# A state-space block and a ternary FFN on one core: new orders for all engines, other PSUM banks, waits per block, and rebuilt ends

## Chip, cores and metric

One core of a Trainium2 chip runs the whole program. The metric is the device time of one execution in microseconds (us).

## What is computed

Sixteen sequences of 512 rows of 128 numbers. The program is two residual blocks, each with a layer norm ahead and behind:

```
x = x + layernorm(attn(layernorm(x)))
x = x + layernorm(ffn(layernorm(x)))

attn(x): xn = layernorm(x) * w + b;  x_ssm, z = split(xn @ W_in)
         xc = silu(causal_conv4(x_ssm) + conv_b)
         dt_low, B, C = split(xc @ W_x);  delta = softplus(dt_low @ W_dt + b_dt)
         h[t] = exp(delta[t] * A) * h[t-1] + delta[t] * B[t] * xc[t]   (16 states per channel, 256 channels)
         y = (sum over states of h * C + xc * D) * silu(z);  returns x + y @ W_out
ffn(x):  h = silu(x @ w1 * s1) * (x @ w2 * s2);  h = gelu(h @ h1 * hs1);  h = gelu(h @ h2 * hs2);  returns h @ w3 * s3
```

w1, w2, h1, h2, w3 hold only -1, 0 and 1.

## The kernel before, in words

One batch is one sequence. Its recurrence is cut into 16 units: unit k takes one half of the 256 channels (k // 8) and two states (k % 8), as tiles of 128 x 1024. For each unit, ScalarE writes two decays, exp(delta * A), into one of two PSUM rings (`decays`, L342); POOL writes the input, du * B, into one of six slots of `state` (`inputs`, L627); VectorE scans decay and input in place (`scans`, L809) and multiplies by C into the slot (`products`, L820); TensorE adds the product, turned, into `y_ps` (`units`, L1010). B and C rows are computed by TensorE, stored to DRAM (`store_rows`) and loaded back spread over all partitions: `b_wide` eight loads a batch, `c_wide` sixteen into two slots, all from SP's queue.

Every engine has a list of its own, `step(s)`, written out by hand, and the engines meet by counting semaphores alone. A step is the recurrence of batch s. Into the same step are woven works of other batches: of s+2 the first norm, of s+1 the way from the norm to delta and du (convolution as four shifted matmuls, `x_conv_silus`, `copy_x_dbl`, `softplus_*`, `take_series`, `deltas`, `delta_u`), of s-1 the end of the recurrence, `project_out`, two norms and the FFN's first layers, of s-2 and s-3 the FFN's other layers and the result. So `all_steps` runs steps -2 to 18: steps 6 to 13 in a hardware loop of pairs (`Fori`), the others written out. A batch begins on VectorE with `cut_decays`, a memset of two columns of delta (L900), which releases the decays.

Norms: VectorE takes `bn_stats` of four row blocks, POOL makes mean and variance from them by seven small works (`moments`), then one power for 1/sqrt (`root`; `pre_root` makes two nested norms at once, with 15 small works), and POOL or ScalarE applies them to rows (`both_norms` writes xh, `outer_norm` writes xl, `o1_normed`, `x2_normed`, `finish`).

FFN: w1, w2 and h2 and their rows are split into an upper and a lower part (fp32r), and each product is a sum of two matmuls (three if the weights' lower parts aren't all zero, which VectorE and TensorE find out at the start: `weights_lower`, `lower_largest`); h1 and w3 are plain fp32. Upper parts are ScalarE copies (`upper_rows`, `first_gelus_upper`), lower parts differences: `lower_rows` (VectorE) and `lower_first_gelus` (POOL). `second_layer`, `third_layer` and `last_layer` first wait for all four blocks of 128 hidden rows (`h0_ready`, `g1hi_ready` with `lo_ready`, `g2_ready`), then issue all their matmuls. All results outside y and the rings go through three PSUM banks, `work[0]` to `work[2]`; a constant per kind of work says which (L167 to L170), and `freed` names the reader that must be done before.

ScalarE holds one function table at a time. `exp_table` loads the table of exp and log by hand behind each silu or gelu group, in every step; the loads of the silu and gelu tables stand ahead of the first work that needs them. 

At the start, eleven early loads go out from SP (x first), fifteen others from ScalarE's queue; TensorE waits for all early ones, for the shifted convolution weights (L995) and for skip_diag (L998) before its first work.

The waiting lines the prediction rests on:

```
1238 pe.wait_ge(early_loaded, EARLY)
1239 pe.wait_ge(setup_done, SETUP)
1240 pe.wait_ge(conv_ready, 1 + DC)
1170 pe.wait_ge(g1hi_ready, (b + 1) * HC)
1171 pe.wait_ge(lo_ready, (b + 1) * HC)
 898 dve.wait_ge(du_ready, s.i + ahead + 1)
```

## Time and profile before

| what | us |
|---|---|
| median of three runs (lowest, highest) | 1245.25 (1243.65, 1246.58) |
| the profiled execution's own time | 1247.31 |
| its span, first to last instruction | 1245.3 |
| busy: VectorE (DVE) | 1075.9 |
| busy: ScalarE (ACT) | 1057.9 |
| busy: TensorE (PE), matmuls | 1041.1 |
| busy: POOL | 1026.4 |

The times below count from the span's start. Busy time adds up instructions, which overlap by up to 0.1 us on one engine, so a wait is read from the starts and from the view of waits, not from what busy time leaves. Mean granted TensorE clock: 0.962.

### The profile page before, as it was taken

The numbers are of one execution on the slowest core, as the hardware profiler recorded it, in microseconds if no ns is written. First come the engines' busy times: TensorE is split into PE (matmuls) and PEld (weight loads), VectorE is DVE, ScalarE is ACT, GpSimd is POOL, SyncE is SP. The second block draws the span as 40 slices with busy tenths as digits, with TensorE's granted clock in tenths as the row PEclk, the third lists the DMA queues.
The fourth block names the chain that finished last, engine by engine and source line by source line (L and its number), as shares of the span: only waits on it lengthen the run. The fifth ranks groups of instructions, "written<-read, shape, count | busy, mean of one in ns | idle before, by whom it ended". The sixth has DMA issues, their size and how long they took to land.

```text
span 1245.3 us, 18497 instructions
## 1 busy us (share of the span) xinstructions
PE 1041.1 (84%) x4801; PEld 679.3 (55%) x4801; DVE 1075.9 (86%) x972; ACT 1057.9 (85%) x1433; POOL 1026.4 (82%) x1303
## 2 busy tenths in 40 slices
PE   2375899898989989798989989898989989877965
PEld 1144556565656556465656556565656647555533
DVE  0499999999999999999999999999999999999510
ACT  3676789999999998898989899898989899986765
POOL 4575889999999999889798979889798988888432
PEclk9786899999999999999999999999999999999987
DMA  4457474746556564647555474746565574743100
GB/s 139 179 186 232 145 253 141 239 150 228 176 193 210 170 229 157 237 152 224 163 193 199 168 234 150 238 145 217 174 195 195 162 242 146 247 142 139 59 0 18
DMA packets 84735, 219.91 MB, mean 177 GB/s; under 512 B 8945, under 2 KB 34225, under 8 KB 84401
## 3 DMA queue, kind: packets, MB, share of 16 engines
q1 hardware_dynamic: 82928, 216.01, 52.0%
q10 hardware_dynamic: 1728, 3.04, 0.7%
q8 instruction: 27, 0.44, 0.1%
q14 instruction: 52, 0.42, 0.1%
HBM read 213.77 MB, written 5.24 MB: 176 GB/s over the span
## 4 chain that ended last, share of the span: by engine, by line
PE 22%; issue 18%; ACT 18%; POOL 17%; DVE 16%; DMA 6%; SPq 1%; POOLq 1%; ACTq 0%; DVEq 0%
POOL state L627 9%; PE work L1027 8%; DVE ring L809 7%; ACT ring L342 5%; DVE state L820 4%; PE work L1053 4%; PE y L1010 4%; DMA x_in<-in_x 3%; ACT L330 3%; DMA c_wide<-bc_rows 3%; PE work L1105 2%; ACT L499 2%; ACT whole L499 1%; POOL x L724 1%; ACT L514 1%
## 5 line engine op out<-in xcount | busy, mean ns | idle before, releaser
L627 POOL TENSOR_TENSOR state<-du,b_wide 128x1024 f32<-128x1024 f32 x256 | 602.9, 2378 | 20.2 <-DVE du L893 12.5
L809 DVE TENSOR_TENSOR_SCAN ring<-ring,state 128x1024 f32<-128x1024 f32 x256 | 586.5, 2291 | 34.6 <-ACT ring L342 26.2
L342 ACT ACTIVATE ring<-delta,a_neg 128x512 f32<-128x512 f32 x512 | 334.0, 681 | 58.3 <-DVE state L820 48.7
L820 DVE TENSOR_TENSOR state<-ring,c_wide 128x1024 f32<-128x1024 f32 x256 | 311.3, 1216 | 10.5 <-DMA c_wide<-bc_rows 5.1
L1010 PE MATMUL y<-ident,state 128*128 128x128 f32 x2048 | 267.1, 279 | 24.0 <-DVE state L820 23.9
L1010 PEld LDWEIGHTS y<-ident,state 128*128 128x128 f32 x2048 | 239.3, 144 | 79.1 <-issue 35.2
L1027 PE MATMUL work<-hid_a,h 128*128 128x512 f32 x512 | 226.0, 595 | 17.1 <-ACT whole L514 16.9
L330 ACT ACT_TABLE_LOAD x131 | 168.1, 1283 | 19.4 <-DMA skip<-in_skip 17.1
L1027 PEld LDWEIGHTS work<-hid_a,h 128*128 128x128 f32 x512 | 94.8, 190 | 136.9 <-issue 136.5
L755 POOL TENSOR_TENSOR hid_b_lo<-whole,hid_b_hi 128x512 fp32r<-128x512 f32 x64 | 94.6, 1486 | 60.3 <-ACT hid_b_hi L525 28.6
L1105 PE MATMUL work<-xn_t,w_conv 128*128 128x512 f32 x256 | 120.3, 615 | 8.7 <-ACT xn_t L393 7.8
L1053 PE MATMUL work<-xf_hi,w_hi 128*128 128x512 f32 x128 | 61.0, 476 | 53.4 <-DVE xf_lo L867 24.3
L1053 PE MATMUL work<-hid_b_hi,h_hi 128*128 128x512 f32 x256 | 76.6, 422 | 6.7 <-issue 6.7
L1105 PEld LDWEIGHTS work<-xn_t,w_conv 128*128 128x128 f32 x256 | 48.9, 197 | 60.6 <-issue 50.8
L1053 PE MATMUL work<-hid_b_lo,h_hi 128*128 128x512 f32 x256 | 71.3, 401 | 0.0
L1053 PEld LDWEIGHTS work<-xf_hi,w_hi 128*128 128x128 f32 x128 | 25.3, 197 | 75.7 <-issue 52.1
L1027 PE MATMUL work<-hid_a,w 128*128 128x512 f32 x128 | 60.7, 618 | 1.7 <-ACT hid_a L535 1.7
L535 ACT ACTIVATE hid_a<-work,scales 128x512 f32<-128x512 f32 x64 | 43.9, 688 | 17.8 <-PE work L1053 16.6
L514 ACT ACTIVATE whole<-work,scales 128x512 f32<-128x512 f32 x64 | 43.7, 683 | 17.8 <-PE work L1027 17.5
L1053 PEld LDWEIGHTS work<-hid_b_lo,h_hi 128*128 128x128 f32 x256 | 49.1, 192 | 12.0
L1053 PEld LDWEIGHTS work<-hid_b_hi,h_hi 128*128 128x128 f32 x256 | 44.6, 193 | 15.7 <-issue 9.1
L1053 PE MATMUL work<-xf_lo,w_hi 128*128 128x512 f32 x128 | 52.7, 412 | 0.0
(127 smaller groups left out, 1487.3 us busy)
## 6 DMA issues: line engine op xcount, KB each, us to landing
c_wide<-bc_rows SPq DMA_DIRECT2D x256, 512.0 KB, 3.9
b_wide<-bc_rows SPq DMA_DIRECT2D x128, 512.0 KB, 5.1
x_in<-in_x SPq DMA_DIRECT2D x16, 256.0 KB, 4.3
x_res<-in_x SPq DMA_DIRECT2D x16, 256.0 KB, 2.8
out<-out_t SPq DMA_DIRECT2D x16, 256.0 KB, 2.5
state<-in_h ACTq DMA_DIRECT2D x1, 1024.0 KB, 5.5
h<-in_h ACTq DMA_DIRECT2D x1, 1024.0 KB, 10.9
bc_rows<-dbl SPq DMA_DIRECT2D x16, 64.0 KB, 1.6
```

The lines of the kernel that those rows point to most:

```text
L330: nc.scalar.preload_act_table_set("natural_log_exp_and_others")
L342: nc.scalar.activation(ring[k % RING][:, j, :], delta[:, s.slot(ahead), c, :], ACT.Exp, scale=a_neg[:, c, n:n + 1]).then_inc(decay_ready, 1)
L514: nc.scalar.activation(whole[:, o % 2, :], work[SECOND[o]][:, :], ACT.Gelu, scale=hs1[:, o:o + 1]).then_inc(g1_ready, 1)
L535: nc.scalar.activation(hid_a[:, o, :], work[THIRD[o]][:, :], ACT.Gelu, scale=hs2[:, o:o + 1]).then_inc(g2_ready, 1)
L627: nc.gpsimd.tensor_tensor(state[:, k % H_SLOTS, :, :], du[:, s.slot(ahead), c:c + 1, :].to_broadcast([P, B_GROUP, SEQ]), b_wide[:, g, :, : ...
L755: nc.gpsimd.tensor_tensor(hid_b_lo[:, o, :], whole[:, o % 2, :], hid_b_hi[:, o, :].bitcast(F32), ALU.subtract).then_inc(lo_ready, 1)
L809: nc.vector.tensor_tensor_scan(row, row, state[:, k % H_SLOTS, :, :].rearrange("p j t -> p (j t)"), 0.0, ALU.mult, ALU.add).then_inc(scan_ ...
L820: nc.vector.tensor_tensor(state[:, k % H_SLOTS, :, :], ring[k % RING][:, :, :], c_wide[:, k % C_SLOTS, :, :], ALU.mult).then_inc(prod_read ...
L1010: done = mm(y_ps[:, t, :], rows[:, t * P:(t + 1) * P], ident[:, :], is_transpose=True, start=False, stop=last, skip_group_check=True)
L1027: done = mm(bank[:, :], w[:, k, o * P:(o + 1) * P], rows[:, k, :], start=k == 0, stop=k == HC - 1)
L1053: done = mm(bank[:, :], w[name][:, k, o * P:(o + 1) * P], rows[:, k, :], start=part == 0 and k == 0, stop=part == len(parts) - 1 and k == ...
L1105: done = mm(work[CONV[c]][:, :], w_conv[:, k, c * P:(c + 1) * P], xn_t[:, k:k + SEQ], start=k == 0, stop=k == TAPS - 1)
```

## The change

It does six things. (1) Loads: identity, nw and nb go out from ScalarE, the convolution's weights behind x on SP, all large weights on SP behind those; each first user waits for its own group only. For batch 0 the first norm's moments come from `bn_aggr` on VectorE, and VectorE writes xh; the weights' lower parts are reduced ahead of the steps. (2) `pre_root` takes 12 small works where it took 15. (3) For the last batch (15) moments come from `bn_aggr`, and `add_x`, `x2_normed`, `add_x2` and `lower_first_gelus` are VectorE's. (4) `exp_table` is left out in steps that need no exp. (5) The first matmul group of the second and last layers, and of the third, waits block by block. (6) All five lists and the banks are new: among others the first norm's turn and xn_t are made one step earlier, unit 14's product and all result statistics move one step later.

In the lists below the added and unchanged lines stand (the removed ones are in the kernel above); indents are cut.

```diff
- ROOT_STEPS = {"pre": 15, "o1": 11, "x2": 10, "fin": 11}
+ MOMENT_STEPS = 7
+ ROOT_STEPS = {"pre": 12, "o1": 11, "x2": 10, "fin": 11}
...
-         NORMED, DBL, PROJECT, ROWS, LAST, RESULT = 0, 0, 1, 2, 1, 0
-         CONV, GATE, DELTA, GATED = (1, 0), (2, 2), (0, 2), (0, 1)
-         FIRST, FIRST2 = (2, 0, 1, 2), (1, 0, 0, 1)
-         SECOND, THIRD = (1, 2, 1, 2), (1, 0, 2, 0)
- 
+         NORMED, DBL, PROJECT, ROWS, LAST, RESULT = 1, 0, 1, 2, 0, 2
+         CONV, GATE, DELTA, GATED = (2, 0), (1, 1), (2, 1), (1, 0)
+         FIRST, FIRST2 = (2, 1, 2, 2), (0, 1, 0, 1)
+         SECOND, THIRD = (0, 2, 0, 2), (0, 1, 0, 1)
...
+ rows = [(ident[:, :], ident_d), (nw[:, :], norm_w), (nb[:, :], norm_b)]
+ conv = [(du[:, 0, :, :].rearrange("p c t -> p (c t)"), conv_w_d.partition_broadcast(P)), (du[:, 1, 0, 0:DI], w_ssm_d)]
+ early = [(w_z[:, :], w_z_d), (cb[:, :], conv_b), (w_x[:, :, :], w_x_d), (w_dt[:, :], w_dt_d), (bdt[:, :], b_dt),
           (skip[:, :], skip_d)]
...
+     c_groups(s, 0, range(0, 3))
      store_out(s, -3)
+     c_groups(s, 0, range(3, 6))
      load_residual(s, 0)
      c_groups(s, 0, [6])
      load_x(s, 2)
+     store_rows(s, 1)
      c_groups(s, 0, [7, 8])
      b_groups(s, 1, [0])
      c_groups(s, 0, [9])
+     b_groups(s, 1, [1, 2])
...
+     c_groups(s, 0, [14, 15])
  sp.dma_start(x_in[:, :, :], x_of[0, 0]).then_inc(x_loaded, 16)
+ for to, source in conv:
+     sp.dma_start(to, source).then_inc(conv_loaded, 16)
  for to, source in early:
      sp.dma_start(to, source).then_inc(early_loaded, 16)
+ sp.wait_ge(conv_loaded, CONV_IN)
+ stand(sp, sp_passed)
+ for to, source in weights:
+     sp.dma_start(to, source).then_inc(weights_loaded, 16)
+ for to, source in late:
+     sp.dma_start(to, source).then_inc(late_loaded, 16)
...
      decays(s, 0, [0, 1])
      second_gelus(s, -2, [0, 1])
+     exp_table(s, 0)
      decays(s, 0, [2, 3])
      gated_rows(s, -1, [1])
+     decays(s, 0, [4])
+     finish(s, -3)
+     decays(s, 0, range(5, 8))
      second_gelus(s, -2, [2, 3])
+     exp_table(s, 0)
+     decays(s, 0, [8, 9])
...
+     decays(s, 0, [14, 15])
      softplus_abs(s, 1, [0])
      softplus_relu(s, 1, [0])
      softplus_abs(s, 1, [1])
      softplus_exp(s, 1)
+     softplus_log(s, 1)
      decays(s, 0, [16])
      upper_rows(s, -1)
+     decays(s, 0, [17])
+     softplus_relu(s, 1, [1])
+     decays(s, 0, [18])
      result(s, -2)
+     decays(s, 0, [19])
      gates(s, -1, [0, 1])
+     softplus_tail(s, 1)
+     z_silus(s, 1, [1])
+     gates(s, -1, [2])
+     exp_table(s, 0)
      decays(s, 0, [20, 21])
      gates(s, -1, [3])
+     exp_table(s, 0)
      decays(s, 0, range(22, 26))
      first_gelus(s, -1, [0])
+     first_gelus_upper(s, -1, [0])
+     first_gelus(s, -1, [1])
+     exp_table(s, 0)
      decays(s, 0, [26])
+     gated_rows(s, 0, [0])
+     decays(s, 0, [27, 28])
      first_gelus_upper(s, -1, [1])
+     decays(s, 0, [29])
      first_gelus(s, -1, [2])
      first_gelus_upper(s, -1, [2])
      first_gelus(s, -1, [3])
      first_gelus_upper(s, -1, [3])
+     exp_table(s, 0)
      decays(s, 0, [30, 31])
+     normed_rows(s, 2)
+ for to, source in rows:
+     act.dma_start(to, source).then_inc(rows_loaded, 16)
+ act.wait_ge(rows_loaded, ROWS_IN)
...
+ if aggregated:
+     pool.wait_ge(aggr_done[norm], TT)
+     wait(pool, done, base)
+     pool.sem_inc(done, MOMENT_STEPS)
+ else:
...
+ less = moments("pre", b, first(s, ahead))
+ nc.gpsimd.tensor_scalar(vn[:, :], mv["pre"][:, :, 1], 1.0 + EPS, EPS * EPS, ALU.mult, ALU.add).then_inc(done, 1)
+ nc.gpsimd.tensor_scalar(nmean[:, :], mv["pre"][:, :, 0], 0.0, less, ALU.add, ALU.mult).then_inc(done, 1)
+ pool.wait_ge(done, base + 9)
+ nc.gpsimd.tensor_tensor(r2[:, :], vn[:, :], mhalf[:, :], ALU.pow).then_inc(done, 1)
  nc.gpsimd.tensor_tensor(rstd["pre"][:, :], ve["pre"][:, :], mhalf[:, :], ALU.pow).then_inc(done, 1)
...
+ inputs(s, 0, [0, 1])
+ root(s, -3, "fin", yn_ready)
+ inputs(s, 0, [2, 3])
  add_x2(s, -3)
+ inputs(s, 0, [4])
  root(s, -1, "o1", o1n_ready)
+ inputs(s, 0, [5])
+ outer_norm(s, 1)
  add_x(s, -1)
+ inputs(s, 0, [6, 7])
  root(s, -1, "x2", xf_ready)
  x2_normed(s, -1)
+ inputs(s, 0, range(8, 13))
  pre_root(s, 2)
+ inputs(s, 0, [13, 14])
+ both_norms(s, 2)
  inputs(s, 0, [15])
+ lower_first_gelus(s, -1, range(0, 4))
...
+     if aggregated:
+         for t in range(TT):
+             dve.wait_ge(stats_done[norm], b * TT + t + 1)
+             stand(dve, dve_passed)
+             nc.vector.bn_aggr(mv[norm][:, t, :], bn[norm][:, t, :]).then_inc(aggr_done[norm], 1)
+ def both_norms(s, ahead):
+     b = s.i + ahead
+     dve.wait_ge(rstd_done["pre"], b * ROOT_STEPS["pre"] + 11)
+     stand(dve, dve_passed)
+     for t in range(TT):
+         nc.vector.tensor_scalar(xh[:, t, :], x_in[:, t, :], nmean[:, t:t + 1], r2[:, t:t + 1],
+                                 ALU.add, ALU.mult).then_inc(xh_ready, 1)
...
      lower_largest()
  cut_decays(s, 0)
+ products(s, -1, [14])
  scans(s, -1, [15])
+ result_stats(s, -3)
  products(s, -1, [15])
  scans(s, 0, [0])
  gate(s, -1, [1])
  products(s, 0, [0])
  scans(s, 0, [1])
  add_residual(s, -1)
+ add_x2(s, -3)
  products(s, 0, [1])
  scans(s, 0, [2])
+ o1_stats(s, -1)
  products(s, 0, [2])
  scans(s, 0, [3])
  products(s, 0, [3])
  scans(s, 0, [4])
  products(s, 0, [4])
+ add_x(s, -1)
  scans(s, 0, [5])
+ x2_stats(s, -1)
  products(s, 0, [5])
  scans(s, 0, [6])
  pre_stats(s, 2)
+ x2_normed(s, -1)
  products(s, 0, [6])
  scans(s, 0, [7])
+ products(s, 0, [7])
  lower_rows(s, -1)
  scans(s, 0, [8])
+ gate(s, 0, [0])
+ scans(s, 0, [9])
  gated_products(s, -1, [0])
  products(s, 0, [8])
+ take_series(s, 1)
  gated_products(s, -1, [1])
  products(s, 0, [9])
+ gated_products(s, -1, [2])
  scans(s, 0, [10])
+ gated_products(s, -1, [3])
  products(s, 0, [10])
+ scans(s, 0, [11, 12])
  products(s, 0, [11])
+ deltas(s, 1)
+ lower_first_gelus(s, -1, [0])
  products(s, 0, [12])
  scans(s, 0, [13])
+ lower_first_gelus(s, -1, [1])
+ delta_u(s, 1)
+ lower_first_gelus(s, -1, [2])
  products(s, 0, [13])
+ lower_first_gelus(s, -1, [3])
  scans(s, 0, [14])
...
  pre_stats(Step(0, 0), 0)
+ both_norms(Step(0, 0), 0)
+ dve.wait_ge(conv_loaded, CONV_IN)
...
+ dve.wait_ge(rows_loaded, ROWS_IN)
+ dve.wait_ge(early_loaded, EARLY)
+ stand(dve, dve_passed)
  for c in range(DC):
      nc.vector.tensor_scalar(skip_diag[:, c, :], ident[:, :], skip[:, c:c + 1], None, ALU.mult).then_inc(conv_ready, 1)
+ weights_lower()
...
+ def whole_layer(bank, w, rows, o, ready, b):
      for k in range(HC):
+         if o == 0:
+             pe.wait_ge(ready, b * HC + k + 1)
          done = mm(bank[:, :], w[:, k, o * P:(o + 1) * P], rows[:, k, :], start=k == 0, stop=k == HC - 1)
...
+ for k in range(count):
+     for semaphore, value in ready:
+         pe.wait_ge(semaphore, value + k)
+     for part, (w, rows) in enumerate(parts):
          done = mm(bank[:, :], w[name][:, k, o * P:(o + 1) * P], rows[:, k, :],
                    start=part == 0 and k == 0, stop=part == len(parts) - 1 and k == count - 1)
...
  b = s.i + ahead
- pe.wait_ge(g1hi_ready, (b + 1) * HC)
- pe.wait_ge(lo_ready, (b + 1) * HC)
  freed(s, *releases)
- layer(work[THIRD[o]], "h2", hid_b_hi, hid_b_lo, o).then_inc(l3_ready, 1)
+ ready = [(g1hi_ready, b * HC + 1), (lo_ready, b * HC + 1)] if o == 0 else []
+ layer(work[THIRD[o]], "h2", hid_b_hi, hid_b_lo, o, *ready).then_inc(l3_ready, 1)
...
+         third_layer(s, -2, 0, (g1_ready, -2, HC, 3))
+         units(s, -1, [13])
+         third_layer(s, -2, 1, (xn_ready, 1, 1, 1), (ygts_ready, -1, DC, 1), (h0_ready, -2, HC, 4))
+         units(s, -1, [14, 15])
+         gated_turn(s, -1, 1, (g2_ready, -2, HC, 1), (dbl_ready, 0, 1, 1))
          add_skip(s, 0, 0)
+         project_out(s, -1, (g2_ready, -2, HC, 2), (xn_ready, 1, 1, 1))
+         third_layer(s, -2, 2, (ygts_ready, -1, DC, 2), (g2_ready, -2, HC, 1))
+         third_layer(s, -2, 3, (o1_ready, -1, 1, 1), (g2_ready, -2, HC, 2))
          units(s, 0, [0])
+         w_in(s, 1, 0, (yn_ready, -3, TT, TT), (g1_ready, -2, HC, 4), (relu_ready, 0, DC, 1))
+         units(s, 0, [1])
+         w_in(s, 1, 1, (g2_ready, -2, HC, 3), (ygts_ready, -1, DC, 2), (dbl_ready, 0, 1, 1))
+         w_gate(s, 1, 0, (g2_ready, -2, HC, 4), (o1_ready, -1, 1, 1), (xn_ready, 1, 1, 1))
+         units(s, 0, [2])
          project_x(s, 1, (xconv_ready, 1, DC, 2))
+         units(s, 0, [3, 4])
+         w_delta(s, 1, 0, (xconv_ready, 1, DC, 1))
          w_delta(s, 1, 1, (zgate_ready, 1, 2, 1))
+         last_layer(s, -2, (dbl_ready, 1, 1, 1), (g2_ready, -2, HC, 3))
+         turn_rows(s, -1, (relu_ready, 1, DC, 1), (yn_ready, -3, TT, TT))
+         units(s, 0, range(5, 8))
          first_layer(s, -1, 0, (xfl_ready, -1, 1, 1))
+         first_layer_2(s, -1, 0, (yf_ready, -2, 1, 1), (dbl_ready, 1, 1, 1))
+         first_layer(s, -1, 1, (relu_ready, 1, DC, 2), (g2_ready, -2, HC, 4))
          add_skip(s, 0, 1)
+         w_gate(s, 1, 1, (sg_ready, -1, HC, 2), (relu_ready, 1, DC, 2))
+         first_layer(s, -1, 2, (sg_ready, -1, HC, 1))
+         first_layer_2(s, -1, 1, (zgate_ready, 1, 2, 2), (sg_ready, -1, HC, 2))
+         first_layer_2(s, -1, 2, (h0_ready, -1, HC, 1))
+         first_layer(s, -1, 3, (sg_ready, -1, HC, 3))
+         units(s, 0, [8])
+         first_layer_2(s, -1, 3, (h0_ready, -1, HC, 2))
+         second_layer(s, -1, 0, (h0_ready, -1, HC, 3))
+         second_layer(s, -1, 1, (sg_ready, -1, HC, 4))
+         units(s, 0, [9])
+         gated_turn(s, 0, 0, (h0_ready, -1, HC, 4), (zgate_ready, 1, 2, 2))
          second_layer(s, -1, 2, (g1_ready, -1, HC, 1))
          second_layer(s, -1, 3, (g1_ready, -1, HC, 2))
+         units(s, 0, [10])
+         turn_normed(s, 2, (ygts_ready, 0, DC, 1), (zgate_ready, 1, 2, 2))
          units(s, 0, [11])
+         turn_result(s, -2, (g1_ready, -1, HC, 4), (yn_ready, -3, TT, TT))
+         units(s, 0, [12])
      return step
+ pe.wait_ge(rows_loaded, ROWS_IN)
```

## Rows read from the trace of the kernel before

**Rows 1.** Busy us by stretch: length, PE, PEld, DVE, ACT, POOL, clock, DMA, GB/s

```profile
57.43:118.83 61.40, 36.97 (x168) 25.74 (x168) 56.06 (x41) 43.43 (x56) 41.06 (x38) 0.75 0.61 198
257.02:326.36 69.34, 62.95 (x300) 41.41 (x300) 67.08 (x62) 64.46 (x90) 65.43 (x82) 1.00 0.59 195
606.12:676.81 70.69, 63.39 (x303) 41.30 (x301) 66.60 (x61) 64.12 (x88) 62.52 (x82) 1.00 0.57 190
1099.00:1170.60 71.60, 57.52 (x288) 40.42 (x288) 65.48 (x56) 55.37 (x77) 56.05 (x60) 0.95 0.38 129
1170.60:1245.30 74.70, 48.01 (x153) 28.04 (x152) 8.63 (x24) 42.78 (x53) 21.63 (x54) 0.84 0.03 8
```

**Rows 2.** VectorE's waits, 606-677 (total, times, longest); last row 326-396

```profile
DVE ring L809 <- ACT ring L342: 2.3, 3, 1.3
DVE o L847 <- PE work L1080: 0.5, 1, 0.5
...
DVE ring L809 <- POOL state L627: 0.9, 2, 0.6
```

**Rows 3.** ScalarE in time (start, us): loop; last, written-out step

```profile
591.26 1.28 ACT L514 ACT_TABLE_LOAD   x1 [1.67 <-PE work L1027]
592.55 0.69 ACT L514 ACTIVATE whole<-work,scales 128x512 f32<-128x512 f32 x1
...
379.54 1.28 ACT L514 ACT_TABLE_LOAD   x1
```

**Rows 4.** VectorE in order of time, two scans and what follows

```profile
540.14 2.29 DVE L809 TENSOR_TENSOR_SCAN ring<-ring,state 128x1024 f32<-128x1024 f32 x1
542.34 0.68 DVE L832 TENSOR_TENSOR z_gate<-y,z_gate 128x512 f32<-128x512 f32 x1
...
549.44 2.29 DVE L809 TENSOR_TENSOR_SCAN ring<-ring,state 128x1024 f32<-128x1024 f32 x1
551.86 1.22 DVE L820 TENSOR_TENSOR state<-ring,c_wide 128x1024 f32<-128x1024 f32 x1
```

**Rows 5.** All engines in order of time, the start

```profile
4.00 0.87 DVE L798 BATCH_NORM_STATS2 bn_pre<-x_in 128x6 f32<-128x128 f32 x4 [3.07 <-DMA x_in<-in_x]
...
10.52 1.74 POOL L698 TENSOR_SCALAR xh<-x_in,small 128x128 f32<-128x128 f32 x4 [0.22 <-POOL small L692]
...
18.97 1.08 PE L1044 MATMUL work<-ident,xh 128*128 128x128 f32 x4 [18.97 <-DVE skip_diag L998]
...
24.18 0.78 ACT L393 ACTIVATE xn_t<-work,nb,nw 128x512 f32<-128x512 f32 x1
...
51.82 2.27 DVE L923 TENSOR_REDUCE lo_max<-h_lo 128x1 f32<-128x2048 f32 x1
...
57.43 0.06 DVE L900 MEMSET delta<- 128x2 f32 x1
```

**Rows 6.** All engines in order of time, the end

```profile
1174.85 2.02 PE L1080 MATMUL work<-w_out,yg_t 128*128 128x128 f32 x16 [0.78 <-ACT yg_t L353]
...
1183.78 1.26 POOL L724 TENSOR_TENSOR x<-o,x_res 128x512 f32<-128x512 f32 x1 [1.76 <-ACT o L358]
...
1189.43 1.75 POOL L735 TENSOR_SCALAR o<-x,small,rstd_x 128x128 f32<-128x128 f32 x4 [0.24 <-POOL small L669]
...
1193.01 0.69 DVE L867 TENSOR_TENSOR xf_lo<-work,xf_hi 128x512 fp32r<-128x512 f32 x1 [7.06 <-ACT xf_hi L486]
...
1201.70 13.97 PE L1027 MATMUL work<-hid_a,h 128*128 128x512 f32 x32 [0.17 <-DVE hid_a L911]
...
1218.54 2.05 PE L1053 MATMUL work<-hid_b_hi,h_hi 128*128 128x512 f32 x4 [2.88 <-issue]
...
1225.15 1.09 PE L1053 MATMUL work<-hid_b_hi,h_hi 128*128 128x512 f32 x4
...
1233.69 0.69 ACT L374 ACTIVATE yf<-work,s 128x512 f32<-128x512 f32 x1 [2.49 <-PE work L1027]
```

**Rows 7.** The line of deltas on VectorE: ns min/median/max

```profile
L885 DVE TENSOR_TENSOR delta<-delta,du x16: 1200/1969/2396, 49.1 to 1091.1; 128x1024 f32<-128x1024 f32 x16
```

279 lines of the change are left out of this document (104 added, 175 removed).

## The prediction

> **What bounds the kernel now.** I first cut the span at the sixteen memsets that open a batch on VectorE (the first one and the last product are in the rows) and read busy time by stage [rows 1]. The kernel is a start without scans (57.4 us), sixteen steps, and an end without scans (74.7 us). In the steps VectorE is busy for 66 to 67 us of 69 to 71; ScalarE, POOL and TensorE each for 61 to 65. So VectorE's own order is the bound and the other three leave it little air. In the end VectorE is busy for 8.6 of 74.7 us: there one batch's chain of small works, engine by engine, is the bound. Of 1245.3 us, 132.1 (57.4 + 74.7) are ends.
>
> Then I read what VectorE waits for in one step of the hardware loop [rows 2]: 2.3 us in three waits for ScalarE's decays, 0.5 for the projection, and some 0.6 in smaller ones, 3.4 in all; in a written-out step the largest group is 0.9 us for POOL's inputs, of about 2 in all. A step written out takes 69.3 us, one in the loop 70.7 [rows 1]. ScalarE's order in time shows a reason [rows 3]: in the loop the table load ahead of the first gelu stands behind the wait for the matmul (1.67 us idle, then 1.28 us of load), in a written step it runs before the matmul is done.
>
> The distance between starts on VectorE gives prices [rows 4]: a scan followed by another unit's work starts it 2.20 us later, a scan followed by its own product 2.42. A product directly behind its scan costs 0.22 us.
>
> **Terms of the sum.** They are made against the profiled execution, 1247.3 us (its span 1245.3 and 2.0 around it); the median of the runs is 1245.25, 2.1 lower, so 2.1 comes off at the end.
>
> **1. Start, to the first memset (57.43).** Now [rows 5] the input's statistics begin at 4.00, POOL's rows xh end at 12.26, but TensorE turns them only at 18.97, since it waits for all early loads and skip_diag; ScalarE writes xn_t at 24.18, after it has split the weights; delta_u ends at about 51.8, then VectorE reduces the weights' lower parts until 57.43. After the change the turn waits only for the identity and xh. Statistics 4.00 + 0.87; four bn_aggr, which no row shows: between 0.9 (the price of four bn_stats) and 2, I take 1.1, being the like operation on six numbers; POOL's four small works with one power about 1.9, from the same kind of works in the old root; xh on VectorE about 1.0 (POOL 1.74); turn 1.08; xn_t 0.78: that is 10.7, say 11.0 for xn_t's end against 24.96. From there to delta_u's end it was 26.9; the log now follows the exp without a table load between (1.28 less): 25.6, so 36.6. The reductions move ahead of this chain; of 5.6 us only lower_largest and the handshake with TensorE stay (0.8). I take 38.0: **-19.4**. Covers: the split of the weights now lies beside w_in, nearly 10 us of matmuls; if the weights, now queued on SP behind the convolution's loads, land later than about 17, x_conv waits for it. The eight b_wide loads now wait behind the next batch's x, that is behind outer_norm on POOL; they were 9 us ahead of need and stay some 5 ahead. If nothing landed before the old 17.1, w_in would start at 18.3 instead of 11.0: -12. Best case -21.
>
> **2. First step (61.4).** Less to do in it for the next batch (its norm has moved ahead), but TensorE comes cold, as before: 0, between -2 and +2.
>
> **3. The fourteen steps from 118.83 to 1099.00 (980.2 us, 70.0 each).** A loop step of 70.7 without its 3.4 us of waits is 67.3. Of five products directly behind their scans three remain (units 3, 4, 7): -0.4, so about 66.8 without waits. What waits does the new order leave? I laid its lists beside each other by the durations of the rows. ScalarE loses one table load of fifteen per step, 1.28, since gates 0 to 2, the tail and z share one. The decays stay a unit ahead, mostly with 0.2 to 1 us to spare. The first gelu's matmuls start per block as soon as the third product h0 stands, and the load ahead of that gelu finds them done, so the loop's loss of [rows 3] goes. POOL sheds four small works of the first norm. Late next, I find two: unit 8's input, behind the whole root and x2_normed on POOL, and unit 15's decays, behind two gelus with their copies and two table loads. Unknown is the sum of such waits: between 0 and the present 3.4; written-out steps have about 2. I take 1.5, nearer to them than to 0: 68.3 a step, 14 x -1.7 = **-24**, between -45 (no waits) and 0. Removing the load is worth something only as long as ScalarE's order ends last at unit 15.
>
> By the Trainium skill, "ScalarE: Activation LUTs", section "What ACT_TABLE_LOAD costs", a switch costs 2.66 us with its drain; terms 1 and 3 would each gain 1.4 us more, in term 3 per step at most. The trace disagrees: the gelu starts 1.29 us after its load started [rows 3].
>
> SP: three c_wide loads now go ahead of store_out, and c6 stands behind load_residual, which waits for add_x; two slots make each load due a product and a scan later, which that order keeps. I cost it at nothing; uncovered it is one landing, some 4 us, in a step. The new bn_aggr waits are in the ends alone, and TensorE's waits per block hold its queue only where the old single wait held it longer.
>
> **4. Last step to the last product (71.6).** In it VectorE has little of a next batch: 70, **-1.6** (0 to -4).
>
> **5. End (74.7).** Rows of the end are [rows 6]. project_out no longer stands behind a third layer: -0.9. The moments of two norms by bn_aggr instead of seven POOL works: -0.5 each. add_x on VectorE at the price of a like tensor_tensor there (0.69 for 1.26): -0.55. x2_normed on VectorE, 1.0 for 1.75: -0.75. So xf_lo ends 3.2 earlier after the last product. From its end (1193.70) to the second layers' start it was 8.0; without the reload of the silu table between gates 1 and 2, and with the first block not waiting for the fourth: 6.5. The second layers keep their 13.97. From their end (1215.67) to yf's start it was 18.0: TensorE idled 2.9 until the last lower part was there and then ran four matmuls in 2.05 instead of 1.09. By blocks, with lower parts on VectorE (0.69 for 1.26), the turn of the result (0.5) and the third layer's first three blocks fill the wait; third layer 0 ends some 2.6 after the second layers, three more at 1.9, last layer 3.5 with only its last block waiting, a little for the previous batch's finish on ScalarE: 12.3. That makes -7.2 in all from xf_lo to yf. Behind yf: moments -0.5, add_x2 on VectorE -0.55. Together **-11.4**; -6 if bn_aggr costs 0.5 each and TensorE still idles long enough to fall to its lower speed, -13 at best.
>
> Sum: -19.4 + 0 - 24 - 1.6 - 11.4 = -56.4, so 1190.9, and against the median **about 1190 us**.
>
> **Rivals.**
> A. The new order only moves the waits: VectorE waits as long as now at units 8 and 15, steps stay at 70.0. For it: only 0.4 us of VectorE's own time goes, and all four engines are above 87% in a step. Against it: the loads and waits above are real. 1190 + 24 = 1214.
> B. VectorE and POOL collide more. deltas took from 1.20 to 2.40 us [rows 7]; it now stands beside both_norms and the inputs on POOL, series beside an input. If all three such works take 2.40 (+3.6, less the 0.8 already in a step), steps become 71.1 and the whole 1190 + 14 x 2.8 = 1229. The Trainium skill, "SBUF — State Buffer", section "SBUF: two separate sides", says that VectorE and GpSimd take a shared port for a whole instruction and the other blocks. The spread of [rows 7] agrees with that; the old order shows it already, though, so the rise isn't sure.
> C. Slower. TensorE's third layer 1 stands in a bank that it gets only after ScalarE's normed_rows, now the very last work of ScalarE's step, behind unit 15's decays; units 14 and 15, the second gated turn, project_out and so VectorE's add_residual queue behind it. I see it some 3 us into a step and no wait. Each us later than add_residual's turn goes into the step; from 4 us per step on (14 x 4 = 56) the ends are eaten up: with 4.5, 1253.
> D. The start doesn't shorten, because loads set it: 1190 + 7 = 1197 at the bound; inside the range.
>
> **Chances.** Forecast, with D: 0.62 (1168 to 1206). A 0.26, B 0.07, C 0.05. Two tenths of a per cent, 2.5 us, is about what a measurement of this kernel can tell. Both A and B stay faster, so faster 0.94; slower 0.04 from C, 0.02 for C's edge in between. The range takes the forecast's bounds and A: 1168 to 1222.
>
> **What the changed profile would show.** First memset at 37 to 40, xn_t's first row ended by 12. Steps of 68.3, in the loop no longer than written out; VectorE's remaining waits at the scans of units 8 and 15; ACT_TABLE_LOAD fewer by over sixteen. From the last product to the span's end 63 us, the wait ahead of the third layer below 1 us and its matmuls at the short duration. Wrong would be: steps of 70 (A), the works of rows 7 all long (B), add_residual waiting for microseconds (C).

## The result and the profile after

The kernel after takes 1237.01 us in the median (1236.20 to 1238.37), the kernel before 1245.91 us beside it: ratio 0.9934, 95% interval 0.9919 to 0.9948. It is faster by 0.7%, but 47 us slower than forecast and above the range. The profiled execution took 1238.4 us, its span is 1236.5.

Busy time by stretch in the kernel after, cut as in [rows 1]: the first step, two loop steps, the last written-out step ahead of batch 15, the last step, the end.

```profile
39.30:99.24 59.94, 38.07 (x168) 27.56 (x168) 56.55 (x39) 43.55 (x57) 46.83 (x38) 0.76 0.66 226
240.60:311.60 71.00, 64.33 (x302) 42.10 (x301) 68.20 (x61) 62.92 (x88) 63.52 (x79) 0.98 0.57 190
526.66:598.35 71.69, 65.63 (x302) 42.69 (x301) 68.24 (x61) 62.93 (x88) 63.12 (x79) 0.95 0.54 188
1028.46:1104.62 76.16, 65.30 (x295) 42.99 (x294) 72.29 (x56) 62.84 (x88) 57.32 (x63) 0.93 0.53 175
1104.62:1174.99 70.37, 59.57 (x299) 43.35 (x297) 67.01 (x60) 56.61 (x78) 55.75 (x64) 0.93 0.38 129
1174.99:1236.50 61.51, 44.11 (x152) 26.21 (x152) 14.68 (x45) 22.99 (x40) 11.88 (x30) 0.90 0.05 14
```

Term by term against [rows 1, 5]:

| stage | before | after | difference | forecast |
|---|---|---|---|---|
| start to the first memset | 57.43 | 39.30 | -18.1 | -19.4 |
| first step | 61.40 | 59.94 | -1.5 | 0 |
| fourteen steps | 980.2 | 1005.4 | **+25.2** | **-24** |
| last step | 71.60 | 70.37 | -1.2 | -1.6 |
| end | 74.70 | 61.51 | -13.2 | -11.4 |

Four terms came within 2 us. The fourteen steps take 71.8 us each instead of 68.3. VectorE, the bound, is busy for 68.2 us in a loop step where [rows 1] has 66.6, and for 72.3 in the step of 76.16. It isn't idle more. These are its waits in the step from 526.66 (total, times, longest), to be held against [rows 2]:

```profile
DVE ring L840 <- ACT ring L361: 2.0, 2, 1.7
DVE bn_pre L815 <- DMA x_in<-in_x: 0.4, 1, 0.4
DVE state L851 <- DMA c_wide<-bc_rows: 0.4, 1, 0.4
DVE o L878 <- PE work L1170: 0.3, 1, 0.3
```

Together 3.1 us, hardly less than the 3.4 of before. What makes VectorE's own time longer stands in the groups of lines of its three works with two inputs in SBUF: series, deltas, delta_u (ns, shortest, median, longest of sixteen).

```profile
L906 DVE SCALAR_TENSOR_TENSOR du<-sp_u,du x16: 1351/3572/8149, 33.2 to 1074.3; 128x1024 f32<-128x1024 f32 x16
...
L916 DVE TENSOR_TENSOR delta<-delta,du x16: 1202/1206/2552, 34.6 to 1094.3; 128x1024 f32<-128x1024 f32 x16
...
L924 DVE TENSOR_TENSOR du<-delta,x_conv x16: 1206/1404/1709, 36.0 to 1099.7; 128x1024 f32<-128x1024 f32 x16
```

The series takes 3.57 us in the median for 1.2. VectorE and POOL in order of time show why, in a loop step and in the last written-out step:

```profile
562.65 11.71 POOL L647 TENSOR_TENSOR state<-du,b_wide 128x1024 f32<-128x1024 f32 x5
...
571.90 3.58 DVE L906 SCALAR_TENSOR_TENSOR du<-sp_u,du 128x1024 f32<-128x1024 f32 x1
574.30 1.24 POOL L662 TENSOR_TENSOR ve_pre<-bn_pre 128x4 f32<-128x4 f32 x1
575.40 0.74 DVE L984 SCALAR_TENSOR_TENSOR hid_a<-work,scales,whole 128x512 f32<-128x512 f32 x1
...
1067.40 13.99 POOL L647 TENSOR_TENSOR state<-du,b_wide 128x1024 f32<-128x1024 f32 x6
...
1074.32 8.15 DVE L906 SCALAR_TENSOR_TENSOR du<-sp_u,du 128x1024 f32<-128x1024 f32 x1
```

POOL issues inputs 8 to 12 back to back. The series begins beside them and ends 1.1 us after the fifth has ended (562.65 + 11.71 = 574.36 and 571.90 + 3.58 = 575.48); POOL's next small work, 0.2 us long elsewhere, takes 1.24 while the series runs. In the last written-out step no root follows, POOL goes on with inputs, and the series stands for 8.15 us, to 1.1 us behind the sixth. So a long bar on VectorE hides a wait here: the view of waits doesn't name it. How long the wait is hangs on where the series starts. In eleven of the fifteen steps it starts 0.12 to 0.14 us before POOL's running input ends, and POOL's next input still goes first: those are the 3.57 and the 8.15. In the other four it starts 0.6 to 2.3 us before that end and gets in right behind it (1.70 to 3.38 us). By the Trainium skill, "SBUF — State Buffer", section "SBUF: two separate sides", whichever of the two engines starts first holds the shared ports for its whole instruction, and the other blocks. The trace agrees with the block; but the 8.15 us span the starts of three more inputs, and VectorE did not get in between them.

The start and the end went nearly as forecast (all engines in order of time; [rows 5, 6] answer to them):

```profile
4.95 0.41 DVE L820 BATCH_NORM_AGGREGATE mv_pre<-bn_pre 128x2 f32<-128x6 f32 x4
...
11.34 0.78 ACT L412 ACTIVATE xn_t<-work,nb,nw 128x512 f32<-128x512 f32 x1
...
35.98 1.36 DVE L924 TENSOR_TENSOR du<-delta,x_conv 128x1024 f32<-128x1024 f32 x1
...
39.30 0.06 DVE L931 MEMSET delta<- 128x2 f32 x1
...
1193.24 0.69 DVE L898 TENSOR_TENSOR xf_lo<-work,xf_hi 128x512 fp32r<-128x512 f32 x1 [1.83 <-ACT xf_hi L507]
...
1200.05 14.00 PE L1113 MATMUL work<-hid_a,h 128*128 128x512 f32 x32
...
1226.56 0.69 ACT L393 ACTIVATE yf<-work,s 128x512 f32<-128x512 f32 x1 [2.82 <-PE work L1113]
```

From the last product, xf_lo ends 18.9 us later (23.1 before), the second layers start 6.1 after that (8.0), yf starts 12.5 after their end (18.0), and 9.9 us follow (11.6): -4.2, -1.9, -5.5, -1.7. TensorE idles 0.87 us ahead of the turn of the result and the third layer, as the prediction had it (below 1).

### The profile page after: what moved, and what is told of

It is laid out like the page before. It is cut to its first block and busy times, and to the rows that moved or that the text cites. A ratio compares the mean times of both kernels' runs of the same rounds, so it can differ in the third digit from the quotient of the medians.

```text
span 1236.5 us, 18358 instructions
## 1 busy us (share of the span) xinstructions
PE 1059.8 (86%) x4801; PEld 695.5 (56%) x4801; DVE 1111.3 (90%) x1002; ACT 1011.2 (82%) x1396; POOL 1009.2 (82%) x1213
## 5 line engine op out<-in xcount | busy, mean ns | idle before, releaser
L851 DVE TENSOR_TENSOR state<-ring,c_wide 128x1024 f32<-128x1024 f32 x256 | 310.5, 1213 | 10.1 <-DMA c_wide<-bc_rows 7.0
L1093 PEld LDWEIGHTS y<-ident,state 128*128 128x128 f32 x2048 | 242.6, 145 | 70.7 <-issue 34.2
L1113 PE MATMUL work<-hid_a,h 128*128 128x512 f32 x512 | 246.1, 636 | 13.1 <-DVE hid_a L984 13.1
L1113 PEld LDWEIGHTS work<-hid_a,h 128*128 128x128 f32 x512 | 101.0, 203 | 141.8 <-issue 116.9
L773 POOL TENSOR_TENSOR hid_b_lo<-whole,hid_b_hi 128x512 fp32r<-128x512 f32 x60 | 79.9, 1340 | 38.1 <-ACT hid_b_hi L546 33.6
L1143 PE MATMUL work<-hid_b_hi,h_hi 128*128 128x512 f32 x256 | 105.1, 410 | 0.6 <-POOL hid_b_lo L773 0.4
L1143 PE MATMUL work<-hid_b_lo,h_hi 128*128 128x512 f32 x256 | 101.0, 395 | 0.0
L906 DVE SCALAR_TENSOR_TENSOR du<-sp_u,du 128x1024 f32<-128x1024 f32 x16 | 56.3, 3516 | 4.6 <-ACT sp_u L498 4.6
L535 ACT ACTIVATE whole<-work,scales 128x512 f32<-128x512 f32 x64 | 43.9, 686 | 15.7 <-PE work L1113 15.4
L1143 PEld LDWEIGHTS work<-hid_b_hi,h_hi 128*128 128x128 f32 x256 | 48.2, 188 | 10.7 <-issue 0.8
```

Source lines behind the costliest of these rows:

```text
L535: nc.scalar.activation(whole[:, o % 2, :], work[SECOND[o]][:, :], ACT.Gelu, scale=hs1[:, o:o + 1]).then_inc(g1_ready, 1)
L773: nc.gpsimd.tensor_tensor(hid_b_lo[:, o, :], whole[:, o % 2, :], hid_b_hi[:, o, :].bitcast(F32), ALU.subtract).then_inc(lo_ready, 1)
L851: nc.vector.tensor_tensor(state[:, k % H_SLOTS, :, :], ring[k % RING][:, :, :], c_wide[:, k % C_SLOTS, :, :], ALU.mult).then_inc(prod_read ...
L906: nc.vector.scalar_tensor_tensor(du[:, slot, :, :], sp_u[:, :, :], -2.0, du[:, slot, :, :], ALU.mult, ALU.max).then_inc(series_done, 1)
L1093: done = mm(y_ps[:, t, :], rows[:, t * P:(t + 1) * P], ident[:, :], is_transpose=True, start=False, stop=last, skip_group_check=True)
L1113: done = mm(bank[:, :], w[:, k, o * P:(o + 1) * P], rows[:, k, :], start=k == 0, stop=k == HC - 1)
```

## The experiments

The first question was which of three theories holds the steps up: T, the three works stand behind POOL's tensor_tensors; R1, ScalarE's and TensorE's order alone makes unit 13's scan wait (the 1.7 us above); R2, the loss lies elsewhere in the new order. Of each kernel the table gives the median, the ratio to the kernel before beside it with its 95% interval, and per step, as a mean of the fourteen steps between the second memset and the last: length, the three works, VectorE's idle time and the rest of its busy time. They are worked out from VectorE's instructions in each trace: durations of the three works, gaps between instructions, remainder.

| kernel | us | ratio (interval) | step | series | deltas | delta_u | idle | rest |
|---|---|---|---|---|---|---|---|---|
| before | 1245.9 | | 70.0 | 1.39 | 1.93 | 1.20 | 3.5 | 62.0 |
| after | 1237.0 | 0.993 (0.992-0.995) | 71.8 | 3.69 | 1.58 | 1.49 | 3.2 | 61.8 |
| 1 series later | 1214.0 | 0.972 (0.970-0.974) | 69.9 | 1.51 | 2.01 | 1.70 | 2.9 | 61.8 |
| 2 small works beside it | 1220.9 | 0.980 (0.976-0.984) | 70.6 | 1.71 | 2.77 | 1.75 | 2.5 | 61.8 |
| 3 gated product first | 1236.2 | 0.991 (0.990-0.992) | 71.7 | 2.66 | 2.85 | 1.58 | 2.8 | 61.8 |
| 4 ends alone | 1212.8 | 0.973 (0.972-0.974) | 69.9 | 1.21 | 2.15 | 1.20 | 3.4 | 61.9 |
| 5 = 1, input 15 held | 1199.5 | 0.963 (0.961-0.964) | 69.0 | 1.43 | 1.28 | 1.58 | 2.9 | 61.9 |
| 6 = 5, c3 first | 1199.4 | 0.962 (0.961-0.964) | 68.8 | 1.40 | 1.25 | 1.54 | 2.7 | 61.8 |
| 7 before, series moved | 1283.3 | 1.030 (1.028-1.031) | 72.7 | 2.45 | 1.97 | 1.20 | 5.2 | 61.9 |
| 8 after, single waits | 1290.8 | 1.035 (1.033-1.037) | 75.2 | 3.82 | 1.20 | 1.40 | 7.0 | 61.8 |
| 9 = 4, input 15 held | 1221.6 | 0.980 (0.978-0.981) | 70.5 | 1.26 | 1.21 | 1.55 | 4.5 | 62.0 |
| 10 after, input 12 held | 1212.9 | 0.973 (0.971-0.974) | 69.6 | 1.22 | 1.32 | 3.55 | 1.9 | 61.7 |
| 11 = 10, input 15 held | 1211.9 | 0.972 (0.971-0.974) | 69.5 | 1.22 | 1.23 | 3.42 | 1.9 | 61.7 |
| 12 all three | 1269.4 | 1.020 (1.018-1.021) | 73.7 | 1.22 | 1.27 | 1.64 | 7.9 | 61.7 |
| 13 = 12, c loads first | **1195.1** | 0.958 (0.957-0.960) | 68.8 | 1.22 | 1.26 | 1.62 | 2.8 | 61.9 |

The last column stays between 61.7 and 62.0 in all fifteen: a step is 61.8 us of work whose length no edit changes, the three works, and idle time.

**1. The series later on VectorE.**

```diff
                 products(s, 0, [8])
-                take_series(s, 1)
                 gated_products(s, -1, [1])
...
                 gated_products(s, -1, [3])
+                take_series(s, 1)
                 products(s, 0, [10])
```

> One edit to the kernel after: on VectorE the series (take_series) goes from behind product 8 to behind the fourth gated product, where POOL is by the clock of the profile in the small works of the next norm's root. Theory T (the series stands still in VectorE's queue until POOL's running input is over, 3.35 us for 1.2 in the loop and 8.15 in the last written-out step, and all that is behind it in the queue comes later): series 1.2 to 1.7 us, no scan of unit 13 waits 1.0 to 1.75, steps 69 to 70 for 71.8, 1237 - 14 x 2.2 = 1206 us (1200 to 1212). Rival R1 (the wait of unit 13 comes from ScalarE's and TensorE's new order by itself): series short, that wait stays at 1.0 to 1.75, about 1210 to 1215. Rival R2 (the loss lies elsewhere in the new order, the series is covered): 1230 to 1240.

1213.95 us, 2 us above T's range and by its number inside R1's. The series falls to a median of 1.22, and unit 13's wait, which R1 said would stay, is gone from all steps. That is T; R1 in its pure form and R2 are out. Steps range from 68.4 to 73.0 all the same, since deltas now meets input 15 in some (1.35 in the median, 4.36 at the longest). Two of its steps (length, PE, PEld, DVE, ACT, POOL, clock, DMA, GB/s):

```profile
527.50:595.90 68.40, 63.12 (x302) 41.42 (x301) 66.15 (x61) 62.63 (x88) 65.07 (x79) 1.00 0.58 195
386.80:458.80 72.00, 64.57 (x296) 42.99 (x295) 69.39 (x62) 62.71 (x88) 62.35 (x79) 0.96 0.55 188
```

The first is the forecast's step of 68.3, with deltas at 1.35; in the second deltas took 4.35 and VectorE is busy for 3.2 us more.

**2. POOL's small works beside the series.**

```diff
-                inputs(s, 0, range(8, 13))
+                inputs(s, 0, range(8, 11))
                 pre_root(s, 2)
-                inputs(s, 0, [13, 14])
+                inputs(s, 0, range(11, 15))
```

> One edit to the kernel after, on the other engine: POOL makes the root of the next first norm behind input 10 instead of behind input 12, so that its small works lie beside the series, which keeps its place on VectorE. Theory T: the series takes 1.2 to 1.7 us, except in the last step, which has no such root (8 us stay there); the first gated product behind it comes 2.2 us earlier, so the wait of unit 13 falls by most of itself; inputs 11 and 12 come 5.3 us later and are still ahead of their scans; 1237 - 13 x 2.2 = 1208 us (1202 to 1216). R1: 1212 to 1218. R2: 1230 to 1240, and if VectorE's length of the series does not hang on POOL at all it stays at 3.35.

1220.89 us, 5 us above T's range and 3 above R1's. The series takes 1.22 in the loop without having moved, and 8.14 in the last step, as expected. But deltas rose to 2.77 in the mean: it now meets input 15.

**3. A gated product ahead of the series.**

```diff
-                take_series(s, 1)
                 gated_products(s, -1, [1])
+                take_series(s, 1)
```

> One edit to the kernel after: gated product 1 goes ahead of the series on VectorE, nothing else moves, and the series still meets POOL's input. This parts the series' own length from what it holds up (gated product 1, for which gate 3, the last first layer and the second layers wait). Theory T: series 2.7 to 3.6 us as in the kernel after, gated product 1 ends 3.5 us earlier, so the wait of unit 13 (1.0 to 1.75) goes: 1237 - 14 x 1.0 = 1223 us (1217 to 1230). R1: the wait stays, 1235 to 1239.

1236.18 us: a miss for T's number, and inside R1's range. Unit 13's wait stands in five of fourteen steps where it stood in ten, and the series, later by 0.7 us, took 2.5. But deltas rose by as much (3.23 in the median). The sum of the three works is 7.1 for 6.8, idle time 2.8 for 3.2, and the step is what it was. R1 said that the wait stays; half of it went with the one gated product moved, so that part hangs on the place of the series and not on ScalarE's and TensorE's order by itself. What it gave, the longer works took back.

**4. The ends alone.** The step lists of all five engines and the banks are those of the kernel before, all else is the kernel after (the versions for the last batch put where their POOL twins stood, weights_upper behind normed_rows):

```diff
-        NORMED, DBL, PROJECT, ROWS, LAST, RESULT = 1, 0, 1, 2, 0, 2
+        NORMED, DBL, PROJECT, ROWS, LAST, RESULT = 0, 0, 1, 2, 1, 0
...
             def step(s):
...
+                products(s, 0, [12])
                 take_series(s, 1)
...
+                scans(s, 0, [13])
                 deltas(s, 1)
```

> The start and the end of the kernel after (groups of loads, bn_aggr, the versions on VectorE of the first and the last batch, table loads only where decays follow, waits per block of the FFN's rows) with the order and the banks of the kernel before in all steps. If the ends are worth by themselves what the trace of the kernel after shows there (-18.1 at the start, -1.5 in the first step, -1.2 in the last, -13.2 in the end) and the order of before costs 70.0 a step: 1245.9 - 34 = 1212 us (1208 to 1217). If a part of the ends' gain comes from the new order (table loads shared between gates and z, third layers and the turn beside the last waits): 1217 to 1226. If waits per block cost the steps something: steps above 70.5 and over 1220.

1212.83 us. The ends are worth their 34 us by themselves, and the waits per block cost this order nothing. The new order of the steps took 24 of them back.

**5. POOL's input 15 held until deltas is done** (on top of 1):

```diff
+            def hold(s, ahead):
+                if s.has(ahead):
+                    pool.wait_ge(summed, s.i + ahead + 1)
...
+                hold(s, 1)
                 inputs(s, 0, [15])
                 lower_first_gelus(s, -1, range(0, 4))
```

> The first experiment's kernel (series behind the fourth gated product) with one more edit: POOL's input 15 waits until deltas has ended, so that deltas no longer meets it. In the first experiment's trace deltas takes 1.2 to 4.4 us, 2.05 in the mean, and steps in which it was short and no load was late take 68.4. Theory T (each VectorE work with two inputs in SBUF stands behind POOL's tensor_tensors, and these works are all that keeps the new order from its 68.3): deltas 1.2 to 1.4 in every step, steps 68.4 to 70 with only the late c_wide loads left, 1214 - 14 x 0.9 = 1201 us (1195 to 1207). Rival (POOL, held up by up to 1.3 us at input 15, makes its four lower parts late, and the steps stay): 1210 to 1218.

1199.46 us: a wait added to POOL makes the kernel 14.5 us faster. Deltas is 1.36 at most, steps 67.5 to 71.2.

**6. The fourth c_wide load ahead of store_out** (on top of 5):

```diff
-                c_groups(s, 0, range(0, 3))
+                c_groups(s, 0, range(0, 4))
                 store_out(s, -3)
-                c_groups(s, 0, range(3, 6))
+                c_groups(s, 0, [4, 5])
```

> The kernel of the run before with one more edit: on SP the fourth c_wide load goes ahead of store_out, which waits for POOL's sum with x2. In the traces of the kernel after and of the first experiment product 3 waits 0.3 to 2.4 us for that load in 8 of 14 steps. If that wait goes and nothing takes its place, 0.7 us a step: 10 us below the run before (6 to 13 below). If the next load or scan is late in its stead: within 3 us of the run before.

1199.41 us, no difference. Product 3 no longer waits, and the scan of unit 6 waits up to 1.0 in the same steps. Behind the load something else ended nearly as late.

**7. The old kernel with its series among POOL's inputs.**

```diff
                 products(s, 0, [10])
+                take_series(s, 1)
                 gated_products(s, -1, [3])
...
                 products(s, 0, [12])
-                take_series(s, 1)
```

> The kernel before with one edit: VectorE's series goes from behind product 12 to behind product 10, where POOL issues inputs 11 to 14 back to back; ScalarE has its inputs ready by then. Theory T: the collision alone, without anything else of the change, costs the old order 1.2 to 4.5 us a step; the series takes 2.4 to 6 us for 1.2, steps 71.5 to 74, 1246 + 15 x 2.2 = 1279 us (1264 to 1313). If the length of the series came from the change's other parts (banks, waits, ScalarE's order): series 1.2, 1243 to 1252.

1283.29 us, as T said. VectorE and POOL in order of time in a loop step:

```profile
662.47 10.31 POOL L627 TENSOR_TENSOR state<-du,b_wide 128x1024 f32<-128x1024 f32 x4
...
667.35 3.23 DVE L875 SCALAR_TENSOR_TENSOR du<-sp_u,du 128x1024 f32<-128x1024 f32 x1
670.50 0.74 DVE L911 SCALAR_TENSOR_TENSOR hid_a<-work,scales,whole 128x512 f32<-128x512 f32 x1
```

and the first of VectorE's waits in that step:

```profile
DVE ring L809 <- ACT ring L342: 4.8, 3, 3.1
```

Loop steps take 75.1 us instead of 70.6. Two of the 4.5 are the collision (3.2 for 1.2); the rest is what it holds up: gated product 3 stands behind the series, the second layers wait for it, the gelus for them, and unit 13's scan waits 3.1 us for its decays where it waited 0.6. In the loop steps the series starts 0.2 us after an input of POOL's and waits that one out; in most written-out steps of the same kernel it starts 0.3 to 0.4 us before the end of one (1.4 us long in the step from 396.7), and they take 69.5. A collision of 2 us costs 4.5 when a chain through three engines hangs on what follows it.

**8. The waits per block undone.**

```diff
+                    if o == 0:
+                        pe.wait_ge(ready, (b + 1) * HC)
                     for k in range(HC):
-                        if o == 0:
-                            pe.wait_ge(ready, b * HC + k + 1)
```

The third layer likewise.

> The kernel after with the waits per block undone: the second and the third layer wait for all four blocks of their rows ahead of their first matmul. In the steps the prediction costs the waits per block at nothing. In the end they were to save about 3 us (the first block not waiting for the fourth, third layers begun ahead of the last lower part). So 1237 + 3 = 1240 us (1238 to 1243), steps 71.8 as in the kernel after. Rival (TensorE's queue, held block by block in the steps, is part of the loss there): steps below 71, under 1232 us.

1290.77 us, where 1240 was expected. VectorE's waits in a loop step:

```profile
DVE ring L840 <- ACT ring L361: 5.4, 2, 5.1
```

In the new order gated product 3 stands behind the long series and a scan, and TensorE, in order, waits for it ahead of the first second layer (3.4 to 3.9 us idle, then 9.1 to 10.1 for the sixteen matmuls of its first two groups). In the kernel after these begin some 3 us earlier in the step and take 7.4 to 9.6 with their waits; without a stop they take 7.0. Unit 13's scan waits 4.2 to 5.2 us for its decays, where it waited 1.75 at most. So the waits per block are worth 3.4 us in each step of this order, not nothing; they are also what keeps the long series from costing more. The rest of the 54 us lies behind the last memset (140.1 us for 131.9).

**9. Input 15 held in the old order** (on top of 4, the same wait ahead of input 15):

> The fourth experiment's kernel (ends of the kernel after, order of the kernel before) with one more edit: POOL's input 15 waits until deltas has ended. In the fourth experiment's trace deltas takes 2.13 us in the mean for 1.2, the series 1.21 and delta_u 1.20. Theory T: deltas 1.2 to 1.3, 0.9 us a step less, 1212.8 - 14 x 0.9 = 1200 us (1197 to 1205). That would make the old order, freed of its collision, as fast as the new one freed of its own (1199.4), and the whole difference of the two orders a matter of the three works. Rival (the new order is better by itself by the 1.7 us a step of the prediction): 1208 or more, input 15 or the lower parts late in their stead.

1221.60 us, a miss for T: 8.8 us slower than without, as the rival had it (1208 or more). Deltas is 1.21 everywhere, but POOL stood 2.5 us ahead of input 15, two lower parts ended late, and the scan of unit 15, which waits for decays behind the gelus, waits 1.87 us for 1.21. In the old order the chain of the gelus is as near to the bound as the three works. So the works are not the whole difference of the two orders: with them short in both (4.0 here, 4.2 in experiment 6), a step here idles 4.5 us for 2.7 there. Of these 4.5, 1.1 came with the added wait (3.4 in experiment 4).

**10. Nothing moved, one wait added to the kernel after.**

```diff
-                inputs(s, 0, range(8, 13))
+                inputs(s, 0, range(8, 12))
+                hold(s, 1, series_done)
+                inputs(s, 0, [12])
```

> The kernel after, in which no work moves and one wait is added: POOL's input 12 waits until the series has ended. Theory T (it is POOL's back-to-back tensor_tensors, not the place on VectorE, that hold the series up): series 1.2 to 2.5 us, 8.15 of the last step gone, 1237 - 14 x 1.5 - 5 = 1211 us (1203 to 1222), with deltas meeting input 15 more often as in the second and third experiment (up to 4.6). Rival (POOL's lost time comes back as a late input): 1230 to 1240.

1212.92 us. The series takes 1.22 where it stood for 3.57, in the last step too (ns):

```profile
L913 DVE SCALAR_TENSOR_TENSOR du<-sp_u,du x16: 1211/1216/1224, 33.5 to 1055.4; 128x1024 f32<-128x1024 f32 x16
```

One wait on POOL gives 24 us, as much as the move of experiment 1, although it also stands in the start, where the first memset comes 5.2 us late (44.5 for 39.3). Delta_u now takes 3.55.

**11. Input 15 held as well** (experiment 5's wait on top of 10):

> The kernel after with two waits added and nothing moved: input 12 waits for the series, input 15 for deltas. Theory T: series 1.2 to 2.5, deltas 1.2 to 1.4, steps 68.5 to 70, 1200 us (1194 to 1208). Rival (POOL's waits in these steps make inputs or lower parts late): not under the run with one wait.

1211.92 us, above T's range and, as the rival said, not under experiment 10. Deltas was short already; delta_u stays at a median of 3.67, beside input 15 and two lower parts back to back. The wait for the series stands in the start here too (first memset at 43.9, 4.6 us late). Each cure moved the time at which the next of the three works meets POOL.

**12. All three works free** (on top of 11, with 6's order on SP; the wait for the series only where the step has scans):

```diff
-                inputs(s, 0, [15])
-                lower_first_gelus(s, -1, range(0, 4))
+                lower_first_gelus(s, -1, [0, 1])
+                hold(s, 1, du_ready)
+                inputs(s, 0, [15])
+                lower_first_gelus(s, -1, [2, 3])
```

> The kernel with both inputs held, where series and deltas take 1.22 and 1.23 us but delta_u now takes 3.58, beside input 15 and the first two lower parts, and VectorE waits only 1 us in most steps. Edits: POOL makes the first two lower parts ahead of input 15 and holds input 15 until delta_u has ended; the wait for the series stands only in steps that have scans (in the kernel with both inputs held it also stood in the start and made its first memset 4.5 us late); on SP the fourth c_wide load goes ahead of store_out. Theory T (the three works are what stands between the new order and its time): all three at 1.2 to 1.7 us, steps 66.8 to 68, first memset at 38 to 40, 1212 - 14 x 1.8 - 4.5 - 5 = 1177 us (1172 to 1188), below the 1190 of the prediction. Rival (input 15, later by 3.5 us, or ScalarE's gelus and the decays of unit 15 become late and give it back): 1190 to 1205.

1269.40 us, outside both ranges and slower than the kernel before. The three works are short as expected, but idle time is 7.9 us a step. VectorE's waits in a step:

```profile
DVE state L861 <- DMA c_wide<-bc_rows: 4.8, 1, 4.8
DVE o L888 <- PE work L1180: 2.8, 1, 2.8
```

and SP's DMA issues at its beginning:

```profile
611.69 0.32 SPq L251 DMA_DIRECT2D b_wide<-bc_rows  x1
612.13 6.72 SPq L266 DMA_DIRECT2D c_wide<-bc_rows  x3
```

On SP the last b_wide load, which input 15 frees, stands ahead of the loads for products 14 and 15. Input 15 was moved back, so that load went late, and product 14 waited 4.8 us for its own. The 2.8 us behind it follow from the same: TensorE stood 3.0 us for product 15, its granted clock was 0.57 of full speed in the mean from 620 to 632 us, mostly the lower of its two levels, and project_out's matmuls took 3.25 us for 2.01 in experiment 13.

**13. Those loads first** (on top of 12):

```diff
-                b_groups(s, 1, [7])
                 c_groups(s, 0, [14, 15])
+                b_groups(s, 1, [7])
```

> The kernel of the run before with one more edit, on SP: the last two c_wide loads go ahead of the last b_wide load. In the run before the three works were short (1.22, 1.28, 1.64), but product 14 waited 4.3 to 6.4 us a step for its c_wide load, which on SP's queue stood behind the b_wide load that input 15 frees, and input 15 had been held until delta_u. Theory T (with this gone, the steps show what the new order costs with the three works free): 14 x 5 = 70 us less, TensorE no longer idle long enough to fall to its lower clock ahead of project_out, steps 66.8 to 68.3, 1269 - 14 x 6 = 1186 us (1176 to 1198). Rival (ScalarE's gelus and the decays of unit 15, or input 15 itself, are next in line): steps of 69 or more, 1199 to 1215.

1195.10 us, inside T's range and the fastest version: 4.2% below the kernel before, 3.4% below the kernel after (1195.1 / 1237.0). The lines of the three works (ns):

```profile
L916 DVE SCALAR_TENSOR_TENSOR du<-sp_u,du x16: 1212/1219/1264, 34.2 to 1038.8; 128x1024 f32<-128x1024 f32 x16
...
L926 DVE TENSOR_TENSOR delta<-delta,du x16: 1206/1222/1418, 35.5 to 1051.9; 128x1024 f32<-128x1024 f32 x16
...
L934 DVE TENSOR_TENSOR du<-delta,x_conv x16: 1205/1606/1697, 36.9 to 1056.4; 128x1024 f32<-128x1024 f32 x16
```

Steps take 68.8, not the 66.8 to 68.3 that were expected: idle time is 2.8 us. The largest part of it stands at unit 6's scan, which waits some 1.0 us for ScalarE's decays, 1.3 at most, in thirteen of the fourteen steps.

## Why the prediction was wrong

**Start, first step, last step, end** (terms 1, 2, 4, 5): within 2 us each. The four bn_aggr, costed at 1.1, take 0.41. xn_t ends at 12.12 for the 11.0 of the sum, as a table load of 1.28 stands exposed behind the turn, and delta_u ends at 37.3 for 36.6. Experiment 4 shows that these terms don't need the new order. Rival D didn't come.

**The fourteen steps** (term 3) are the step that failed: "about 66.8 without waits" and "I take 1.5" of waits. After the change VectorE works 68.6 us a step and idles 3.2, so both halves were off, by 1.8 and 1.7.

The first half is **rival B**, with its mechanism and one of its places, at a chance that was too low (0.07). It priced the three works at 2.40 each, the longest of [rows 7], so 7.2; they came to 6.8, above all through the series, at 3.57 and once 8.15, while deltas came down (1.58 for 1.93). The longest of [rows 7] was read as a bound, when it was the rest of one input of POOL's (1.3 us) and the work's own time; how many inputs follow back to back was there to be read from POOL's list in the diff: inputs 8 to 12. Experiments 1, 2, 5, 10 and 13 show the cause, experiment 7 shows it in the old kernel.

The second half is **rival A**: waits stay as long as before. It was right by itself: 3.2 for 3.5, and with all works short still 2.8. In the kernel after the waits stand at unit 13's scan (0.8 us a step in the mean), add_residual (0.75), product 3 (0.5) and in smaller ones. Unit 13's goes when the series moves (experiment 1), but unit 15's comes in its place, and idle time came lowest in experiment 10, at 1.9 us, where delta_u's long bar hides a wait. The 1.5 was a choice between two bounds that no row fixed. The rivals were priced as alternatives. Both came together: 70.0 + 2.2 of works - 0.3 of waits - 0.1 of the rest = 71.8. No case of both stood in the range, whose upper end was A alone with a margin; their two prices added give 1190 + 24 + 39 = 1253, too much, as B's three works at 2.40 each did not come. With the works short (experiment 13) the fourteen steps take 962.6 us: 17.6 of the 24 us that term 3 forecast.

**Late next** was foreseen at unit 8's input and unit 15's decays. Unit 8's scan waits 0.2 to 0.4 in six steps. Unit 15's waits 0.8 to 0.9 in most steps of experiments 5 and 6, and stays hidden in the kernel after, where unit 13's comes first (0.8 to 1.75 in ten of fourteen steps), since its decays end a chain from the gated products behind the series. That one was not seen.

**Edits costed at nothing.** The order of c_wide and store_out makes product 3 wait 0.25 to 2.2 us in nine of fourteen steps; taken away, it gives nothing (experiment 6). The waits per block are not worth nothing in the steps (experiment 8). Rival C didn't come: add_residual waits 0.3 in most steps, 1.7 to 2.5 in four.

**The table load** ahead of the first gelu still waits, 0.97 and 0.99 us in two steps of the kernel after and 0.25 in four; where it waits, the second layer that it needs is not done, against the forecast. In the first experiment's loop it waits for nothing, but the load ahead of the third gelu waits 0.97 us there.

**Open.** What holds the last 2.8 us of idle time in experiment 13 was not taken apart. POOL's next input goes first where the series starts within 0.14 us of the running one's end; in experiment 7, where it starts earlier, it never waits for more than the running one. Why a work that already waits is passed over again, as in the 8.15 us and in 7.04 us in the last step of experiment 3, stays open.
